# Attention and a mixture of experts on one core: expert outputs added by accumulating scatters, value products in pairs, block sums one visit later, first loads reordered

## The chip, the cores and the metric

The kernel runs on one core of one Trainium2 chip. The metric is the device time of one execution in microseconds (us). A matrix product of float32r operands with 512 moving columns is the unit of TensorE work here; an operation between float32 tiles of 512 columns is that of the other engines.

## The reference

`x` is (2, 2048, 512). After a layer norm without parameters, an attention and a mixture of experts both read `xn`, and the result is the sum of all three:

```python
xn = _layernorm(x, axis=-1)
# attention: 16 heads of 32, 2 heads of keys and values, causal
scores = jnp.einsum('bqkgd,bskd->bkgqs', Qg, K) / scale
attn = jax.nn.softmax(jnp.where(causal, -jnp.inf, scores), axis=-1)
out = jnp.einsum('bkgqs,bskd->bqkgd', attn, V).reshape(Bx, Tx, C) @ Wo + bo
# experts: 8 of width 352, the best 2 for each token, and a shared one of width 704
g = jax.nn.silu(jnp.einsum('td,edh->teh', x, w_gate)) * jnp.einsum('td,edh->teh', x, w_up)
routed = jnp.einsum('teh,ehd,te->td', g, w_down, comb)      # x here is xn
shared = jax.nn.silu(x @ sw_gate) * (x @ sw_up) @ sw_down
x = x + attention(xn) + routed + shared
```

`comb` holds the softmax weight of the two chosen experts of each token and zero elsewhere.

## The kernel before, in words

Every engine runs its own program; they meet at semaphores and, between four stages, at a barrier. A float32 product is made of three float32r products (high by high, high by low, low by high), so each operand is first split by ScalarE (the rounded part, names ending in `_h`) and VectorE (the remainder, `_l`).

1. **Projections and shared expert** (lines up to 780). Eight batches of 512 tokens. SP loads the weights in pieces through `raw`, three buffers; ScalarE and VectorE split them; TensorE makes queries, keys, values, the gate's logits, and the shared expert `hf`, whose low part `hT_l` is made by POOL. The shared expert's product `p_dn` begins when all five low parts of a batch are there. Queries, keys, `xn` and `y` (input plus shared expert) go to HBM. The last batch also works out where each token's two copies lie in a list of slots sorted by expert (`row_i`, `slot_of`), every expert's part filled up to whole tiles of 128.
2. **Attention** (lines 784 to 1326). Eight units (a batch entry and four heads), each cut into four blocks of 512 queries with 4, 8, 12 and 16 steps of 128 keys: 40 steps a unit, 320 in all. In a step TensorE makes the scores of four heads (`p_sc`, three banks, L1274), ScalarE takes their exponentials (`probs`, L1137), and TensorE multiplies them with the values in four column groups of 32 (`weigh`, `p_o`, L1289). Beside this, "pieces" (`p_prep`, two banks, L1252) make the same scores with queries on the partitions for a later block, from which VectorE takes each row's maximum (`chunk_max`, L1171, L1174, L1181); the maxima reach the query tile by eight small DMAs (`set_max`). How many pieces stand beside a step is set by a planner; `layout` sets their order within it. POOL adds the exponentials of the full steps of a block into `prob_sum` (L1093); at the block's end `sums` (L1302, L1307) multiplies the four diagonal steps and `prob_sum` by ones. POOL also scatters the token numbers to their slots. SP loads the queries of all eight first blocks before it sends the first maxima.
3. **Routed experts** (lines 1329 to 1582). 72 tiles of 128 slots, one after another. POOL gathers a tile's rows of `xn` (`xg`, two buffers), TensorE transposes them (`p_xr`, L1551), all engines split weights and activations, and the tile's output leaves `p_yr` by a copy of ScalarE to `ye` (L1493), which SP stores to `slot_out_scratch`. The order within TensorE's visit `t` is: transpose of the hidden tile `t - 1`, gate and up products of `t`, transpose of the input `t + 1`, down products of `t - 1`. ScalarE's visit ends like this:

```python
if after:
    xT_hi(t + 1)
    weights_gu(t + 1, e, REST)
if here:
    weights_dn(t)          # waits for the down products of tile t - 1
if before:
    act.wait_ge(y_done, t)
    act.activation(ye[:], p_y[:], ACT.Copy).then_inc(y_out, 1)      # tile t - 1
```

4. **Output** (lines 1585 to 1726). 32 tiles of 128 tokens: twelve products with the output weights, to which VectorE adds `y` and the two expert outputs, gathered by POOL (`got`, L1657) and weighted (L1701, L1707).

Of the kernel before, what the change touches and what calls it, by code (L numbers as in the profile page):

```python
# [6 lines left out]
ACT = mybir.ActivationFunctionType  # L7
# [5 lines left out]
P = 128  # L13
# [4 lines left out]
def layer_kernel(nc, x, Wq, bq, Wk, bk, Wv, bv, Wo, bo, gate_w, w_gate, w_up, w_down,  # L18
# [13 lines left out]
    SLOT_TILES = 2 * B * T // P + E  # L32
# [16 lines left out]
    xn_d = dram("xn_scratch", (TILES * P, D))  # L49
    qT_d = dram("q_columns_scratch", (2, D, B * T))  # L50
    kT_d = dram("k_columns_scratch", (2, KV, B * T))
    y_d = dram("y_scratch", (TILES, P, D))
    slot_d = dram("slot_token_scratch", (SLOT_TILES * P, 1), I32)
    ys_d = dram("slot_out_scratch", (SLOT_TILES * P, D))
    at_d = dram("attention_scratch", (B * GROUPS, P, T))
    ys_t = ys_d.rearrange("(t p) d -> t p d", p=P)
# [19 lines left out]
    with outer:  # L76
# [7 lines left out]
        slot_of = keep("slot_of", [P, 2, TILES], I32)  # L84
        token = keep("token", [P, TILES], I32)
        row_i = keep("row_i", [P, 2, 2, TILES], I32)
        weight_of = keep("weight_of", [P, 2, TILES])
        expert_of = keep("expert_of", [P, SLOT_TILES], I32)
        slot_token = keep("slot_token", [P, SLOT_TILES], I32)


        with ExitStack() as ctx:
# [14 lines left out]
            raw = sb("raw", [P, 3, GU])  # L107
# [28 lines left out]
            def table(piece, at):  # L136

                return raw[:, piece, at:at + TILES * E].rearrange("p (t e) -> p t e", e=E)

            TE = TILES * E  # L140
            score, tmp, both = table(0, 0), table(0, TE), table(0, 2 * TE)
            chosen = raw[:, 0, 3 * TE:5 * TE].rearrange("p (c t e) -> p c t e", c=2, e=E)
            left = table(1, 0)
# [5 lines left out]
            zero_slots = sb("zero_slots", [P, SLOT_TILES], I32)  # L149
# [3 lines left out]
            owner = xs[:, 0:2, :].rearrange("p a n -> p (a n)")[:, 0:E * SLOT_TILES].rearrange(  # L153
                "p (e s) -> p e s", e=E)
# [12 lines left out]
            gu_lo_pool = sem("gu_lo_pool")  # L167
# [39 lines left out]
            def _(sp):  # L207
# [5 lines left out]
                def load_raw(piece, parts):  # L213

                    if piece < 2 * DK + 1:
                        wait(sp, raw_read, piece - 2)
                    else:
                        sp.wait_ge(gu_lo_pool, piece - 2 * DK)
# [15 lines left out]
                for c in range(0, SC, 2):  # L234
                    parts = [((0, D), sw_down[c * P:(c + 1) * P, :])]
                    if c + 1 < FULL:
                        parts += [((D, 2 * D), sw_down[(c + 1) * P:(c + 2) * P, :])]
                    else:
                        parts += [((D, 2 * D, 0), sw_down[FULL * P:HS, :]),
                                  ((D, 2 * D, S_REST), sw_down[FULL * P:HS, :])]  # L240
# [1520 lines left out]
```

## Time and profile before

| | us |
|---|---|
| median of three runs (2497.02 to 2507.7) | 2503.48 |
| the profiled execution, its own time | 2506.19 |
| its span, from the first to the last instruction | 2503.8 |
| TensorE busy in the span | 2221.7 (89%) |
| VectorE, ScalarE, POOL busy | 1566.9, 1246.2, 1178.7 |
| mean granted clock of TensorE, as a share of full | 0.941 |

The span runs from the first instruction to the last; the 2.4 us beside it lie around the program. Busy time of TensorE counts pipelined products that overlap, so a busy share is no share of its peak. The stages end at about 583, 1838 and 2373 us.

### The profile page before, as it was taken

The page shows a single profiled execution, that of the slowest core. Times are in us where ns is not written, and L with a number is a line of the kernel's source. Part 1 is how long each engine was busy: PE and PEld are TensorE (multiplying, and loading weights), DVE is VectorE, ACT ScalarE, POOL GpSimd, SP SyncE. Part 2 cuts the span into 40 slices and gives each one's busy share as a digit, 9 for nine tenths or more (in the row PEclk, how much of TensorE's full clock was granted, in tenths as well). Part 3 has the DMA queues.
Part 4 walks back from the last instruction along what each step waited for, and adds up shares of the span by engine and source line. Part 5 has one row for each costly group of instructions (what it writes and reads, how often), then busy time and mean ns, then how long its engine had stood idle before and what let it go on. Part 6 is the DMA issues. An engine that isn't in the chain of part 4 may idle for free. (4 is left out here: it accounts for less than half of the span.)

```text
span 2503.8 us, 38737 instructions
## 1 busy us (share of the span) xinstructions
PE 2221.7 (89%) x12420; PEld 1559.1 (62%) x12420; DVE 1566.9 (63%) x2826; ACT 1246.2 (50%) x2349; POOL 1178.7 (47%) x608
## 2 busy tenths in 40 slices
PE   5999999993988998989899898989746999999887
PEld 4777777772554555545455454545335999999765
DVE  3333333343776675767677676756046999999777
ACT  3221222220345554645566464556536999999721
POOL 3111111110258596778959596786741222222166
PEclk9999999996689999999999999989977999999999
DMA  6322232226001102101210200000064222222299
GB/s 194 106 93 89 88 101 93 80 72 151 13 18 35 35 19 48 35 18 35 48 35 19 52 18 22 6 9 10 10 220 140 79 78 75 78 79 78 79 349 319
DMA packets 122761, 195.52 MB, mean 78 GB/s; under 512 B 23856, under 2 KB 48432, under 8 KB 122256
## 3 DMA queue, kind: packets, MB, share of 16 engines
q1 hardware_dynamic: 104768, 149.49, 20.0%
q0 software_dynamic: 13264, 36.04, 4.6%
q10 hardware_dynamic: 4608, 8.39, 0.9%
q8 instruction: 75, 1.23, 0.2%
q14 instruction: 46, 0.38, 0.1%
HBM read 121.95 MB, written 71.37 MB: 77 GB/s over the span
## 5 line engine op out<-in xcount | busy, mean ns | idle before, releaser
L1093 POOL TENSOR_TENSOR prob_sum<-prob_sum,probs 128x2048 f32<-128x2048 f32 x168 | 768.6, 4575 | 346.1 <-ACT probs L1137 331.1
L1137 ACT ACTIVATE probs<-p_sc 128x512 f32<-128x512 f32 (+3 forms) x1184 | 564.5, 529 | 453.9 <-PE p_sc L1277 290.8
L1274 PE MATMUL p_sc<-q_stack,keys 98*128 98x512 f32 (+3 forms) x1280 | 476.5, 407 | 33.1 <-DMA q_stack<-max_T 30.3
L1252 PE MATMUL p_prep<-keys,q_stack 96*128 96x512 f32 (+3 forms) x1280 | 401.7, 398 | 59.1 <-DVE chunk_max L1171 24.3
L1274 PEld LDWEIGHTS p_sc<-q_stack,keys 98*128 98x128 f32 x1280 | 235.8, 194 | 320.5 <-ACT probs L1137 226.4
L1171 DVE TENSOR_REDUCE chunk_max<-p_prep 128x1 f32<-128x1024 f32 x256 | 304.0, 1217 | 91.6 <-PE p_prep L1252 91.4
L1174 DVE CUSTOM_DVE_ANT_0 masked_scores<-p_prep,masked_tail 128x640 f32<-128x640 f32 (+3 forms) x256 | 253.5, 1020 | 124.4 <-PE p_prep L1252 124.2
L1252 PEld LDWEIGHTS p_prep<-keys,q_stack 96*128 96x128 f32 x1280 | 231.1, 201 | 126.7 <-DVE chunk_max L1171 42.2
L1289 PE MATMUL p_o<-probs,v_all 128*32 128x512 f32 (+3 forms) x2368 | 282.3, 550 | 0.4 <-ACT probs L1137 0.4
L1509 DVE TENSOR_TENSOR gu_lr<-w_gu,gu_hr 128x704 fp32r<-128x704 f32 x288 | 243.2, 886 | 15.0 <-issue 11.0
L1458 ACT ACTIVATE gu_hr<-w_gu 128x704 fp32r x288 | 210.7, 783 | 3.4 <-PE p_ur L1569 2.4
L341 POOL TENSOR_TENSOR hT_l<-hf,hT_h 128x512 fp32r<-128x512 f32 x40 | 51.5, 1288 | 334.6 <-ACT hT_h L402 334.6
L1420 POOL COPY index<-slot_token 128x1 int32 (+1 forms) x72 | 38.1, 529 | 338.9 <-PE p_xr L1551 196.1
L1181 DVE CUSTOM_DVE_ANT_0 masked_scores<-p_prep,masked_tail 128x128 f32<-128x128 f32 (+3 forms) x256 | 112.9, 486 | 63.2 <-PE p_prep L1252 63.1
L691 PE MATMUL p_out<-xT_h,gu_h 128*128 128x512 f32 x352 | 140.4, 399 | 0.0
L691 PE MATMUL p_out<-xT_h,gu_l 128*128 128x512 f32 x352 | 139.5, 396 | 0.0
L691 PE MATMUL p_out<-xT_l,gu_h 128*128 128x512 f32 x352 | 139.5, 396 | 0.0
L1518 DVE TENSOR_TENSOR dn_lr<-w_dn,dn_hr 128x512 fp32r<-128x512 f32 (+1 forms) x216 | 135.7, 684 | 2.6 <-ACT dn_hr L1466 2.4
L1213 DVE STREAM_TRANSPOSE sum_T<-p_prep 128x512 f32<-128x512 f32 x32 | 22.9, 717 | 173.1 <-PE p_prep L1307 164.3
L1466 ACT ACTIVATE dn_hr<-w_dn 128x512 fp32r (+1 forms) x216 | 120.5, 622 | 20.3 <-PE p_yr L1582 20.3
L617 DVE TENSOR_TENSOR hf<-p_out,act_g 128x512 f32<-128x512 f32 (+1 forms) x48 | 33.1, 691 | 147.0 <-PE p_out L691 137.4
L1277 PE MATMUL p_sc<-masked_below_diagonal,ident_r 128*128 128x128 f32 x512 | 122.8, 246 | 0.0
(201 smaller groups left out, 4153.7 us busy)
## 6 DMA issues: line engine op xcount, KB each, us to landing
q_stack<-q_columns_scratch SPq DMA_DIRECT2D x96, 256.0 KB, 4.8
slot_out_scratch<-ye SPq DMA_DIRECT2D x72, 256.0 KB, 2.0
xs<-in_L_attn_x SPq DMA_DIRECT2D x8, 1024.0 KB, 7.8
xn_scratch<-xn SPq DMA_DIRECT2D x8, 1024.0 KB, 5.2
q_columns_scratch<-qT_h SPq DMA_DIRECT2D x32, 256.0 KB, 2.0
q_columns_scratch<-qT_l SPq DMA_DIRECT2D x32, 256.0 KB, 2.0
xr<-in_L_attn_x SPq DMA_DIRECT2D x32, 256.0 KB, 2.9
y_scratch<-y_sb SPq DMA_DIRECT2D x32, 256.0 KB, 2.0
```

Source lines behind the costliest of these rows:

```text
L691: ins = pe.matmul(dst, w_(c), x_[:, c, :], start=(c == 0 and j == 0), stop=(c == DK - 1 and j == 2))
L1093: pool.tensor_tensor(prob_sum[:, b % 2], prob_sum[:, b % 2], probs_of(g), ALU.add).then_inc(added, 1)
L1137: act.activation(probs_of(g)[:, h_, q0:QB], p_sc[:, n % SC_BANKS, q0:QB], ACT.Exp, scale=SCALE).then_inc(exp_done, 1)
L1171: dve.tensor_reduce(chunk_max[:, b % 2, at:at + 1], bank, AX.X, ALU.max).then_inc(x_read, 1)
L1174: dve.tensor_tensor_reduce(out=masked_scores[:, n % 2, 0:cols], in0=bank[:, 0:cols], in1=mask[:, 2 * QB - cols:2 * QB], scale=1.0, scalar= ...
L1252: return pe.matmul(bank[:, at:at + cols], q_stack[0:KROWS, u % 2, qb, h_, t * P:(t + 1) * P], k_[:, k0:k0 + cols], start=True, stop=True)
L1274: ins = pe.matmul(bank[:, q0:QB], keys[:, u // 2 % 2, kt * P:(kt + 1) * P], q_stack[:, u % 2, qb, h_, q0:QB], start=True, stop=full(g))
L1277: ins = pe.matmul(bank[:, q0:q0 + P], ident_r[:], above_r[:], start=False, stop=True)
L1289: ins = pe.matmul(p_o[h_ * DH:(h_ + 1) * DH, q0:QB], v_, probs_of(g)[:, h_, q0:QB], start=(kt == 0), stop=end_of_block(g))
L1458: act.activation(gu_h[:, c], w_gu[:, bass.ds(e, 1), c].rearrange("p a b n -> p (a b) n"), ACT.Copy).then_inc(gu_hi, 1)
L1509: dve.tensor_tensor(gu_l[:, c], w_gu[:, bass.ds(e, 1), c].rearrange("p a b n -> p (a b) n"), gu_h[:, c], ALU.subtract).then_inc(gu_lo, 1)
L1518: dve.tensor_tensor(dn_l[0:r, c, :], w_dn[0:r, bass.ds(e, 1), c, :].rearrange("p a n -> p (a n)"), dn_h[0:r, c, :], ALU.subtract).then_inc ...
```

## The change

- **Routed experts.** There is no `slot_out_scratch`. The slot list carries the routing weight beside the token number, ScalarE's copy to `ye` (two buffers now) multiplies by it, and POOL adds the tile into `y_scratch` by an indirect DMA with an addition (`give`). It waits for the tile's `ye` and for the `give` before it. Gathers take their index straight from the slot list. 71 tiles instead of 72.
- **Output.** No gathers and no weighting: one addition per tile. The output weights are loaded and split in four parts.
- **Attention.** `layout` now treats steps in pairs: both value products of a pair stand together, behind three scores of the step that follows. `sums` stands two steps later. The last full step of a block is summed by TensorE and not added by POOL. The four small operations of `fin` are other instructions. The first keys and queries are loaded during the projections into the space of `raw`; two query blocks are loaded before the first maxima are sent and the other loads after.
- **Projections.** ScalarE's and VectorE's first splits are interleaved with the first products, the shared expert's down weights are loaded later, two of POOL's splits go to VectorE, the wait for the low parts of `hf` is one per part, and the statistics of the next batch are taken two at a time.

```diff
@@ attention @@
-                if full(g) and not head_of_block(g):
+                if full(g) and full(g + 1) and not head_of_block(g):
                     adds += 1
...
             def layout(g):
-                mine = BESIDE[g]
-                cut = [len(mine) * j // 3 for j in range(4)]
-                out_ = []
-                for j in range(3):
-                    out_ += [("piece", a) for a in mine[cut[j]:cut[j + 1]]]
-                    if g + 1 < NG:
-                        out_.append(("scores", j))
-                out_.append(("weigh", g))
-                if end_of_block(g):
-                    out_.append(("sums", block_of(g)))
-                if g + 1 < NG:
-                    out_.append(("scores", 3))
-                return out_
+                even = g - g % 2
+                mine = BESIDE[even] + BESIDE[even + 1]
+                cut = [len(mine) * j // 5 for j in range(6)]
+                gap = [[("piece", a) for a in mine[cut[j]:cut[j + 1]]] for j in range(5)]
+                next_ = [("scores", h_) for h_ in range(HG)] if g + 1 < NG else [("none", 0)] * HG
+                if g == even:
+                    out_ = next_[0:2] + gap[0] + next_[2:3] + gap[1] + next_[3:4] + gap[2]
+                else:
+                    out_ = next_[0:1] + gap[3] + next_[1:2] + gap[4] + next_[2:3]
+                    out_ += [("weigh", g - 1), ("weigh", g)]
+                    if g > 2 and end_of_block(g - 2):
+                        out_.append(("sums", block_of(g - 2)))
...
+                    out_ += next_[3:4]
...
-                    for j, g in enumerate(range(last - 4, last)):
+                    for g in range(last - 5 if more else last - 4, last):
...
-                load_k(0)
-                for b in range(2 * NQB):
+                load_q(1)
+                load_q(2)
+                set_max(0)
+                for b in range(3, 2 * NQB):
                     load_q(b)
                 load_k(1)
-                set_max(0)
@@ routed experts @@
-                with sp.Fori(0, SLOT_TILES) as t:
-                    sp.wait_ge(y_out, t + 1)
-                    sp.dma_start(tile(ys_t, t), ye[:]).then_inc(y_stored, 16)
...
-                    pool.tensor_copy(index[:, k:k + 1], slot_token[:, bass.ds(t, 1)]).then_inc(index_set, 1)
-                    wait_apart(pool, index_set, t + 1, passed)
-                    pool.indirect_dma_start(xg[:, k], None, xn_d, bass.IndirectOffsetOnAxis(index[:, k:k + 1], 0)
-                                            ).then_inc(gathered[k], 16)
...
+                def gather(t):
+
+                    wait(pool, xT_done, t - 1)
+                    pool.indirect_dma_start(xg[:, t % 2], None, xn_d, bass.IndirectOffsetOnAxis(slot[:, t, 0:1], 0)
+                                            ).then_inc(gathered[t % 2], 16)
+
+                def give(t):
+
+                    pool.wait_ge(y_out, t + 1)
+                    wait(pool, y_stored, 16 * t)
+                    pool.indirect_dma_start(y_d, bass.IndirectOffsetOnAxis(slot[:, t, 0:1], 0), ye[:, t % 2], None,
+                                            compute_op=ALU.add).then_inc(y_stored, 16)
+
+                gather(0)
+                gather(1)
+                for t in range(SLOT_TILES):
+                    if t + 2 < SLOT_TILES:
+                        gather(t + 2)
+                    give(t)
+                pool.wait_ge(y_stored, 16 * SLOT_TILES)
...
-                        act.activation(ye[:], p_y[:], ACT.Copy).then_inc(y_out, 1)
+                        act.activation(ye[:, 1 - k], p_y[:], ACT.Copy, scale=slot_weight[:, bass.ds(t - 1, 1)]
+                                       ).then_inc(y_out, 1)
@@ output @@
-                    dve.tensor_tensor(acc[:, s_, 0, :], p_a[:, s_], y_in[:, k], ALU.add).then_inc(acc_step, 1)
...
-                    dve.scalar_tensor_tensor(out=acc[:, s_, 2, :], in0=got[:, k, 1, :], scalar=w[1],
-                                             in1=acc[:, s_, 1, :], op0=ALU.mult, op1=ALU.add).then_inc(out_done, 1)
...
+                    dve.tensor_tensor(acc[:, k, :], p_a[:, t % 2], y_in[:, k], ALU.add).then_inc(out_done, 1)
@@ projections @@
-                        if t == 0:
-                            pe.wait_ge(h_lo, FULL * (i + 1))
                         for c in range(FULL):
+                            if t == 0:
+                                pe.wait_ge(h_lo, FULL * i + c + 1)
```

**POOL at the start of the routed experts.** A copy of an index and a gather are one tile. Before, the first three tiles:

```order
L1414 MEMSET h_r 128x32
L1420 COPY index<-slot_token 128x1
L1422 DMA xg<-xn_scratch,index 128x512 [waits index_set]
L1420 COPY index<-slot_token 128x1
L1422 DMA xg<-xn_scratch,index 128x512 [waits index_set]
L1420 COPY index<-slot_token 128x1 [waits gathered0,xT_done_r]
L1422 DMA xg<-xn_scratch,index 128x512 [waits index_set]
```

Now (`y_scratch<-ye` is the adding scatter, `give`):

```order
L1462 MEMSET h_r 128x32
L1466 DMA xg<-xn_scratch,slot_token_and_weight 128x512 x2
L1466 DMA xg<-xn_scratch,slot_token_and_weight 128x512 [waits xT_done_r]
L1473 DMA y_scratch<-ye,slot_token_and_weight 4224x512 [waits y_out_r]
L1466 DMA xg<-xn_scratch,slot_token_and_weight 128x512 [waits xT_done_r]
L1473 DMA y_scratch<-ye,slot_token_and_weight 4224x512 [waits y_stored_r,y_out_r]
```

From the third gather on, a `give` now stands in POOL's order between one gather and the next: the gather of tile `t + 2` stands behind the `give` of tile `t - 1`.

**TensorE in full steps of a long block.** `p_sc` are scores, `p_prep` pieces (two products each), `p_o` value products (four heads). Before, one step and the start of the next:

```order
L1274 MATMUL p_sc<-q_stack,keys 128x512 [waits exp_done] x2
L1252 MATMUL p_prep<-keys,q_stack 128x512 [waits x_read]
L1252 MATMUL p_prep<-keys,q_stack 128x512
L1274 MATMUL p_sc<-q_stack,keys 128x512 [waits exp_done]
L1252 MATMUL p_prep<-keys,q_stack 128x512 [waits x_read]
L1252 MATMUL p_prep<-keys,q_stack 128x512
L1274 MATMUL p_sc<-q_stack,keys 128x512 [waits exp_done]
L1289 MATMUL p_o<-probs,v_all 32x512 [waits exp_done]
L1289 MATMUL p_o<-probs,v_all 32x512 x3
L1274 MATMUL p_sc<-q_stack,keys 128x512 [waits exp_done] x2
```

Now, the end of a pair and the larger part of the next:

```order
L1340 MATMUL p_o<-probs,v_all 32x512 [waits exp_done]
L1340 MATMUL p_o<-probs,v_all 32x512 x3
L1340 MATMUL p_o<-probs,v_all 32x512 [waits exp_done]
L1340 MATMUL p_o<-probs,v_all 32x512 x3
L1325 MATMUL p_sc<-q_rest,k_early 128x512 [waits exp_done] x4
L1303 MATMUL p_prep<-k_early,q_rest 128x512 [waits x_read]
L1303 MATMUL p_prep<-k_early,q_rest 128x512
L1325 MATMUL p_sc<-q_rest,k_early 128x512 [waits exp_done]
L1303 MATMUL p_prep<-k_early,q_rest 128x512 [waits x_read]
L1303 MATMUL p_prep<-k_early,q_rest 128x512
L1325 MATMUL p_sc<-q_rest,k_early 128x512 [waits exp_done]
L1303 MATMUL p_prep<-k_early,q_rest 128x512 [waits x_read]
```

Two scores and then pieces followed each value product; now four scores in a row follow two value products, and the four pieces of two steps stand close together, one score apart.

**SP at the start of attention.** Loads of keys, of queries, and the eight small DMAs of the first maxima (`max_T`). Before:

```order
L1035 DMA keys<-k_columns_scratch 32x2048 x3
L1027 DMA q_stack<-q_columns_scratch 32x4x512 x24
L1035 DMA keys<-k_columns_scratch 32x2048 x3
L1047 DMA q_stack<-max_T 1x16x32 [waits max_done]
L1047 DMA q_stack<-max_T 1x16x32 x7
```

Now:

```order
L1072 DMA q_rest<-q_columns_scratch 32x4x512 x6
L1092 DMA q_early<-max_T 1x16x32 [waits max_done]
L1092 DMA q_early<-max_T 1x16x32 x7
L1072 DMA q_rest<-q_columns_scratch 32x4x512 x15
L1080 DMA k_other<-k_columns_scratch 32x2048 x3
```

Six loads instead of thirty stand ahead of the first maxima.

## Rows read from the trace of the kernel before

**Rows 1.** Stages: length, busy us (and instructions) per engine, granted clock, DMA share, GB/s.

```profile
core 0: us, PE busy (x) PEld busy (x) DVE busy (x) ACT busy (x) POOL busy (x), PEclk, DMA share, GB/s
583.00:1838.00 1255.00, 1091.63 (x6848) 604.45 (x6848) 787.54 (x1506) 635.72 (x1313) 873.18 (x269) 0.92 0.13 31
1838.00:2373.00 535.00, 493.64 (x2880) 457.10 (x2880) 476.01 (x720) 454.07 (x793) 111.14 (x143) 0.96 0.32 103
2373.00:2504.00 131.00, 99.91 (x384) 73.19 (x384) 90.48 (x129) 22.02 (x33) 82.36 (x96) 0.92 0.97 328
```

**Rows 2.** Waits of TensorE in the routed experts: us in total, times, longest.

```profile
PE p_yr L1582 <- DVE hT_lr L1529: 26.5, 2, 23.5
```

**Rows 3.** TensorE in a late visit of the routed experts: start, us, instruction.

```profile
2335.03 0.60 PE L1551 MATMUL p_xr<-ident,xg 128*128 128x128 f32 x4
...
2341.80 0.60 PE L1551 MATMUL p_xr<-ident,xg 128*128 128x128 f32 x4
```

**Rows 4.** ScalarE in the same visit.

```profile
2339.46 0.58 ACT L1493 ACTIVATE ye<-p_yr 128x512 f32<-128x512 f32 x1
```

**Rows 5.** POOL: release by TensorE in that visit; a second indirect DMA in the output stage.

```profile
2335.88 0.56 POOL L1420 COPY index<-slot_token 128x1 int32 x1 [4.46 <-PE p_xr L1551]
...
2375.57 0.95 POOL L1657 DMA_INDIRECT got<-slot_out_scratch,index_c  x1 [0.30 <-issue]
```

**Rows 6.** The gathered tile `xg`: from issue to landing, over 72 gathers.

```profile
DMA to landing us min/median/max: 3.2/3.4/10.3
```

**Rows 7.** TensorE in the projections, 0.3 and 1.8 us after a wait: start, us.

```profile
85.50 0.40 PE L775 MATMUL p_dn<-dn_l,hT_h 128*128 128x512 f32 x1
...
87.03 0.63 PE L775 MATMUL p_dn<-dn_h,hT_h 128*128 128x512 f32 x1
```

**Rows 8.** TensorE in attention: sums, then a value product, each with its successor.

```profile
1695.09 2.35 PE L1302 MATMUL p_prep<-probs,ones_v 128*32 128x512 f32 x32
1697.37 0.73 PE L1274 MATMUL p_sc<-q_stack,keys 98*128 98x512 f32 x2
...
1704.83 1.06 PE L1289 MATMUL p_o<-probs,v_all 128*32 128x512 f32 x8
1705.82 0.74 PE L1274 MATMUL p_sc<-q_stack,keys 98*128 98x512 f32 x2
```

**Rows 9.** Scores in a row in the last block of attention.

```profile
1773.07 0.97 PE L1274 MATMUL p_sc<-q_stack,keys 98*128 98x512 f32 x3
1774.26 0.50 PE L1274 MATMUL p_sc<-q_stack,keys 98*128 98x512 f32 x1 [0.22 <-ACT probs L1137]
```

**Rows 10.** Pieces close together: TensorE's first and third; VectorE's reductions of them.

```profile
1691.94 0.69 PE L1252 MATMUL p_prep<-keys,q_stack 96*128 96x512 f32 x2
...
1693.94 0.74 PE L1252 MATMUL p_prep<-keys,q_stack 96*128 96x512 f32 x2 [0.38 <-DVE chunk_max L1171]
...
1692.66 3.49 DVE L1171 TENSOR_REDUCE chunk_max<-p_prep 128x1 f32<-128x1024 f32 x3 [0.41 <-PE p_prep L1252]
```

**Rows 11.** ScalarE's exponentials two steps apart, in a block of 16 steps.

```profile
1337.36 2.11 ACT L1137 ACTIVATE probs<-p_sc 128x512 f32<-128x512 f32 x4 [0.82 <-PE p_sc L1274]
...
1343.19 2.11 ACT L1137 ACTIVATE probs<-p_sc 128x512 f32<-128x512 f32 x4 [0.82 <-PE p_sc L1274]
```

**Rows 12.** Waits of TensorE in attention: us in total, times, longest.

```profile
PE p_prep L1307 <- POOL prob_sum L1093: 65.2, 14, 14.7
PE p_sc L1274 <- DMA q_stack<-max_T: 30.3, 2, 22.3
...
PE p_prep L1252 <- DMA q_stack<-q_columns_scratch: 13.9, 1, 13.9
```

**Rows 13.** POOL's additions in attention: busy us, mean ns, idle before.

```profile
L1093 POOL TENSOR_TENSOR prob_sum<-prob_sum,probs 128x2048 f32<-128x2048 f32 x168 | 768.6, 4575 | 346.1 <-ACT probs L1137 331.1
```

**Rows 14.** Waits of TensorE in the projections: us in total, times, longest.

```profile
PE p_dn L775 <- POOL hT_l L341: 14.3, 8, 2.0
...
PE p_out L691 <- DVE qT_l L593: 6.0, 1, 6.0
```

More of the change, by code:

```diff
@@ L701, in gu_ready @@
                 def gu_ready(c):
[L702 removed]
+                    return gu_lo, c + 1
                 def gate(i):
@@ L809, in layer_kernel, with keys, queries @@
             SC_BANKS = 3
+            def keys(u):
+                return (k_early, k_other)[u // 2 % 2]
+            def queries(b):
+                n = b % (2 * NQB)
+                return q_rest[:, n - 1] if n else q_early
             p_sc = ctx.enter_context(nc.psum_tensor("p_sc", [P, SC_BANKS, QB], F32))
@@ L1043, in set_max @@
                         for j in range(4):
-                            row = q_stack[KROWS + half:KROWS + half + 1, u % 2, qb]
+                            row = queries(b)[KROWS + half:KROWS + half + 1]
                             dst = row.rearrange("a h (t j q) -> a (h t) j q", j=4, q=DH)[:, :, j, :]
@@ L1128, in weights @@
                             before = OWNER[TAKEN_AT[g] - RING]
-                            if full(before):
+                            if before in ADDED_BY:
                                 act.wait_ge(pv_done, before + 1)
@@ L1299, in sums @@
                     more = full(block_start(b))
-                    for j, g in enumerate(range(last - 4, last)):
+                    for g in range(last - 5 if more else last - 4, last):
+                        q0 = q_first(g)
                         for h_ in range(HG):
-                            ins = pe.matmul(bank[h_ * DH:(h_ + 1) * DH, j * P:QB], ones[:],
-                                            probs_of(g)[:, h_, j * P:QB], start=(j == 0), stop=(j == 3 and not more))
+                            ins = pe.matmul(bank[h_ * DH:(h_ + 1) * DH, q0:QB], ones[:],
+                                            probs_of(g)[:, h_, q0:QB], start=(g == last - (5 if more else 4)),
+                                            stop=(g == last - 1 and not more))
                     if more:
@@ L1326, in _ @@
                             sums(a)
+        passing.close()
         with ExitStack() as ctx:
@@ L1688, in _ @@
-                lower(0, 0)
-                def body(t, k):
-                    if not (isinstance(t, int) and t + 1 == TILES):
-                        lower(t + 1, (k + 1) % RING)
-                    s_ = k % 2
+                    dve.tensor_tensor(at_l[:, t % 2], at[:, t % RING], at_h[:, t % 2], ALU.subtract
+                                      ).then_inc(at_lo, 1)
+                for g in range(GROUPS):
+                    dve.wait_ge(wo_hi, g + 1)
+                    dve.tensor_tensor(wo_l[:, g, :], wo[:, g, :], wo_h[:, g, :], ALU.subtract).then_inc(wo_lo, 1)
+                    if g == 0:
+                        lower(0)
```

364 lines of the change are left out of this document (175 added, 189 removed).

## The prediction

> **What bounds the kernel now.** I read the stages first [rows 1], then what TensorE waits for in each [rows 2, 12, 14], then single visits. TensorE is the engine of the path in all stages but the last. In the routed experts it is busy 494 of 535 us, and from visit to visit it is never free: the transposes of one tile's input stand at 2335.03, those of the next at 2341.80, so a visit takes 6.77 us [rows 3], and 72 of them 487 us. The other 48 us are the start, the end, and one wait of 23.5 us [rows 2]. In attention it is busy 1092 of 1255 us; what it loses lies at the first maxima, and at block ends, where it waits 65.2 us in 14 places for POOL's sums [rows 12]. The output stage has its DMA engines busy 97% of 131 us and TensorE 100 us [rows 1]: there the transfers bound. The granted clock is 0.92 to 0.96 of full in these stages [rows 1], because after waits TensorE runs at 1.2 GHz, the lower of its two levels, for a while: 1.8 us after a wait of 2 us the same product takes 0.63 us that took 0.40 just before [rows 7, 14].
>
> **Projections: -32.** The order of the first splits takes away the wait of 6.0 us for a query's low part [rows 14]: -6. The wait for all five low parts of `hf` occurs in each of eight batches, 14.3 us together [rows 14]; waiting for one part at a time lets the first products run while POOL makes the last part, three products per part: -14. After each of these waits about eight products run at 0.63 instead of 0.40 [rows 7]: 7 x 8 x 0.23 = 13, of which I take 12. Loads, splits and POOL's work that move lie beside products. They cost nothing as long as the down weights are there before the first down product; if they are late, the first batch waits some us once.
>
> **Start of attention: -20.** TensorE waits 13.9 us for the first queries and 22.3 us for the first maxima, which stand behind thirty loads [rows 12]. The early tiles leave only VectorE's two fills of ones ahead of the first piece; I take 4 us off the first wait. Six loads instead of thirty precede the maxima, and their own eight issues remain: I take 16 us off the second. The other loads are needed blocks later.
>
> **Block sums: -65.** An addition of POOL takes 4.575 us [rows 13]. In the longest block there are 11 of them, 50 us, while its 12 full steps take about 2.9 us each (5.83 us for two [rows 11]) and the sum is asked for at the end of step 16, some 47 us in, with POOL's other work still to be fitted. Now there are 10, 46 us, and the sum is asked for two steps later, 53 us in. I take 60 of the 65.2 us away, and 25 us for products at the lower clock behind fourteen waits (some eight of them at 0.2 us each, plus the sums themselves). Against it stands the last full step, which TensorE now sums: a value product of a full step takes 0.99 us to its successor and the sums over four steps of 1280 columns together 2.28 [rows 8]. Two such equations give 0.86 us per 512 columns and 0.13 for starting such a group; 24 blocks have a full step: +20.
>
> **Pairs: +126.** What the pair saves is one start of a column group per two steps: 0.13 us, and some 0.1 before it, on 160 pairs: -37. The Trainium skill ("TensorEngine Tiling (Array Packing)", Key Properties) says that changing the tiling mode drains TensorE; by that rule the pair gains those 37 us, and the trace agrees with the 0.13. But the new order has two waits of its own. First, after two value products ScalarE has nothing left, and four scores follow on three banks: the fourth waits for the first one's exponential. In the last block, where this order already occurs, it starts 1.19 us after the first [rows 9]; unhindered it would be 0.70. Second, the four pieces of two steps now follow at one score's distance. They share two banks, and the third starts 2.00 us after the first, because VectorE has to reduce that one [rows 10]; a reduction takes 3.49 / 3 = 1.16 us. Written out from the first score after the value products: fourth score 1.19, first piece 1.42, third 3.42, fourth 4.58 (one reduction later), a piece of 0.47 and a score of 0.23 behind it, two value products of 2 x 0.86 + 0.23: the pair ends at 7.2. With the narrower pieces of a long block (mean some 0.95 us) the same sum is 6.8, where the trace of before has 5.83 [rows 11]. So +1.0 us for a pair with four pieces; the new order has twelve such pairs in twenty, and for the eight with three or five I take +0.45: 16 us a unit, eight units, +126, the saving already inside. VectorE idles in that time, so nothing else covers it. Bounds: no new wait at all, -37; all twenty pairs at +1.2, +190.
>
> **Routed experts: +291.** The unused 72nd tile goes (-6.8), and so does the 23.5 us wait [rows 2]: there the store of `ye` stood behind the loads of the weights on SP, and it now goes through POOL. But look at what stands behind POOL's new wait. The gather of tile t + 2 stands behind the scatter of tile t - 1, which waits for that tile's `ye`. And `ye` of t - 1 comes after the transposes of tile t + 1 in the same visit. So each gather starts a visit later than now, and a loop closes: transposes of one input, down products, `ye`, scatter, gather, transposes of the next input. Its length is a sum of rows. From the transposes to the end of `ye`: 2339.46 + 0.58 - 2335.03 = 5.01 [rows 3, 4]. ScalarE's end to POOL's start: 0.25, as from TensorE (2335.63 to 2335.88) [rows 3, 5]. The scatter's instruction 0.95 and the gap to the next indirect DMA 0.30 [rows 5]. The gather from issue to landing 3.4 [rows 6]. Together 9.9 us, where a visit takes 6.77. Only if everything between `ye` and the transposes took 1.76 us would it be hidden; the gather's landing alone takes 3.2 at its shortest.
>
> Two things come on top, and the trace has neither. TensorE has 6.8 us of work and would wait some 3 us in each visit; after 2 us it ran at 1.2 GHz [rows 7, 14], and the transposes and nine down products inside the loop would then take up to 2.1 us more (nine at 0.23). I take 1.0. The gather's packets run behind the scatter's: nothing, or at most another landing, 3.4; since it is issued 1.25 us later and a plain gather lands in 3.4, I take 0.4. So 11.3 us a visit (9.9 to 15.4): 71 x 11.3 + 24 (start and end, 48 less the wait of 23.5) = 826, +291. A tile's scatter has a whole visit to land before the next is issued, so the wait between scatters costs nothing below 10 us.
>
> The Trainium skill ("Collectives: The Full Stack", The bandwidth ceiling) says that an addition in a DMA engine needs two source reads and so moved half the bytes per time; no row of before has an adding transfer. By that rule the scatter would stand longer ahead of the gather, and a visit would be nearer 12.5 us, the whole some 85 us more.
>
> **Output: -24, and the seam: +3.** Three transfers of a tile's 256 KB remain of five: 0.6 x 0.97 x 131 = 76 us of DMA, below TensorE's 100 [rows 1], which bounds then. With 7 us of start and end: 107. VectorE loses two operations per tile that nothing will wait for any more. The last scatter has to land ahead of the barrier: +3.
>
> **Sum.** -32 - 20 - 65 + 126 + 291 - 24 + 3 = +279 us on a span of 2503.8, beside which 2.4 us lie in the execution of 2506.19; the median of the runs, 2503.48, is 2.7 us below that, so I add to the median: **2782 us**.
>
> **The rivals.** (a) *The gather is not held up, and the kernel gets faster.* That needs less than 1.76 us from `ye` to the landed input; above that each 0.1 us costs 7 us. Then the experts take 71 x 6.77 + 24 = 505, -30 instead of +291, and the time is 2461. For it speaks only that two buffers of `xg` exist; against it the order of POOL's program and the 3.2 us [rows 6]. 0.08. (b) *The pairs gain, the loop stays.* If the waits of scores and pieces are covered, because VectorE's work spreads better than I wrote out, -37 replaces +126: 2619. For it speaks that the drain is real, and that before, too, pieces were close at times at little cost; against it rows 9 and 10. 0.22. (c) *Adding in HBM is slow.* If a scatter takes another 3.4 us ahead of the gather, the visit is 14.7 us, the experts 1068, the time 3024. It would show as gathers that land late and as waits of one scatter for the other. The trace has no adding transfer to speak against it. 0.10. The forecast: 0.60.
>
> **Range.** The forecast's own bounds are 9.9 to 13.2 us a visit and -37 to +190 for the pairs. Not both go to one side: 2590 to 2920 holds (b) and nearly all of the forecast, and leaves out (a) and (c). A difference of 0.5% is about what a measurement of this kernel can tell from none. Faster needs (a), or (b) with the loop at its shortest and every other term at its better end: 0.09; within 0.5%: 0.02; slower: 0.89.
>
> **What would show it.** In the experts the transposes stand 10 to 12 us apart, TensorE waits in front of each for the DMA of `xg`, POOL's gather follows its scatter within 1.3 us, and the scatter follows `ye` at once; the clock of the stage falls well below 0.96. In attention POOL's sums are hardly waited for, scores wait for exponentials once a pair, pieces wait for VectorE's reductions, and a pair in a long block takes 6.8 us. The output stage is at 107 us with TensorE full and the DMA share near 0.7. I am wrong if the transposes stay 6.8 us apart, or if the pairs are below 5.8 us.

## The result, and the profile after

The changed kernel takes 2879.51 us (median of four runs, 2878.14 to 2888.36), the kernel before 2504.59 on the same chip: a ratio of 1.151, with a 95% interval of 1.148 to 1.154. The profiled run has a span of 2877.2 us, 373.4 above that of before, and a mean granted clock of 0.890 where it was 0.941.

Stages are cut here at instructions of TensorE, alike in both traces: the end of the last `p_dn`, the first score, the end of the last block sum, the end of the last `p_yr`.

| stretch | before, us | after, us | difference | forecast |
|---|---|---|---|---|
| projections | 578.7 | 551.0 | -27.7 | -32 |
| start of attention | 44.9 | 25.5 | -19.4 | -20 |
| attention, from the first score | 1205.2 | 1202.8 | -2.4 | -65 + 126 |
| routed experts | 541.3 | 986.6 | +445.3 | +291 |
| output, with the seam | 133.7 | 111.4 | -22.3 | -24 + 3 |

The whole loss lies in the routed experts. The stages of after, in the columns of [rows 1] (attention, the visits of the experts, the output):

```profile
576.47:1779.30 1202.83, 1110.95 (x7024) 609.15 (x7024) 727.83 (x1496) 628.27 (x1312) 759.37 (x239) 0.97 0.13 29
...
1815.00:2737.00 922.00, 603.41 (x2681) 523.48 (x2680) 466.77 (x673) 429.41 (x739) 176.23 (x134) 0.75 0.24 48
...
2766.00:2877.00 111.00, 89.82 (x384) 73.83 (x384) 46.69 (x68) 22.99 (x37) 1.55 (x1) 0.91 0.80 239
```

In the experts TensorE is busy 603 of 922 us at a clock of 0.75, where it was busy 494 of 535 at 0.96 [rows 1]; every other engine is busy for about half of it or less. So something is waited for. What TensorE waits for in the whole span (us in total, times, longest), beside [rows 2, 12, 14]:

```profile
PE p_xr L1599 <- DMA xg<-xn_scratch,slot_token_and_weight: 340.0, 69, 16.7
PE p_prep L1303 <- DVE chunk_max L1218: 37.9, 101, 1.3
...
PE p_sc L1325 <- ACT probs L1184: 12.4, 56, 0.2
...
PE p_sc L1325 <- DMA q_early<-max_T: 8.5, 1, 8.5
...
PE p_out L722 <- ACT act_g L417: 7.3, 1, 7.3
...
PE p_prep L1360 <- POOL prob_sum L1139: 5.4, 1, 5.4
```

It waits 69 times for a gathered tile; the sums of POOL, 65.2 us in 14 places before [rows 12], are waited for once. One visit of the experts, on TensorE (beside [rows 3]):

```profile
2406.13 1.12 PE L1599 MATMUL p_xr<-ident,xg 128*128 128x128 f32 x4 [4.86 <-DMA xg<-xn_scratch,slot_token_and_weight]
2406.89 0.78 PE L1630 MATMUL p_yr<-dn_hr,hT_hr 128*128 128x512 f32 x1
2407.47 0.63 PE L1630 MATMUL p_yr<-dn_lr,hT_hr 128*128 128x512 f32 x1
...
2410.45 0.45 PE L1630 MATMUL p_yr<-dn_hr,hT_lr 96*128 96x512 f32 x1
...
2419.87 1.12 PE L1599 MATMUL p_xr<-ident,xg 128*128 128x128 f32 x4 [4.77 <-DMA xg<-xn_scratch,slot_token_and_weight]
```

The same visit on ScalarE (beside [rows 4]) and on POOL (beside [rows 5]); below, from issue to landing of the gathered tile, min, median and max (beside [rows 6]):

```profile
2411.04 1.67 ACT L1513 ACTIVATE dn_hr<-w_dn 128x512 fp32r x3 [1.81 <-PE p_yr L1630]
2412.62 0.67 ACT L1540 ACTIVATE ye<-p_yr,slot_token_and_weight 128x512 f32<-128x512 f32 x1
```

```profile
2413.56 1.59 POOL L1473 DMA_INDIRECT y_scratch<-ye,slot_token_and_weight  x1 [10.89 <-ACT ye L1540]
2415.46 1.00 POOL L1466 DMA_INDIRECT xg<-xn_scratch,slot_token_and_weight  x1 [0.30 <-issue]
```

```profile
DMA to landing us min/median/max: 4.0/4.2/7.8
```

Read them in the order of time and the loop closes: transposes at 2406.13, nine down products, most of 0.63 us (0.40 before), the copy to `ye` done at 2413.29, POOL's scatter at 2413.56 after 10.89 us of idling, the gather at 2415.46, the next transposes at 2419.87. That is 7.16 + 0.27 + 1.90 + 4.41 = 13.74 us, and the 68 visits from the transposes at 1813.10 to the last at 2747.41 take as much on average.

In attention, ScalarE's exponentials of one pair in a block of 16 steps (beside [rows 11]) and TensorE at the start of such a pair (beside [rows 9, 10]):

```profile
1295.05 3.04 ACT L1184 ACTIVATE probs<-p_sc 128x512 f32<-128x512 f32 x6 [5.56 <-PE p_sc L1325]
...
1301.79 3.04 ACT L1184 ACTIVATE probs<-p_sc 128x512 f32<-128x512 f32 x6 [1.69 <-PE p_sc L1325]
...
1308.52 2.56 ACT L1184 ACTIVATE probs<-p_sc 128x512 f32<-128x512 f32 x5 [1.69 <-PE p_sc L1325]
```

```profile
1294.51 0.97 PE L1325 MATMUL p_sc<-q_rest,k_early 98*128 98x512 f32 x3
1295.70 0.50 PE L1325 MATMUL p_sc<-q_rest,k_early 98*128 98x512 f32 x1 [0.22 <-ACT probs L1184]
1296.04 0.51 PE L1303 MATMUL p_prep<-k_early,q_rest 96*128 96x512 f32 x2
...
1297.62 0.74 PE L1303 MATMUL p_prep<-k_early,q_rest 96*128 96x512 f32 x2 [0.19 <-DVE chunk_max L1221]
```

From the scores of this pair with four pieces to those of the next it takes 6.74 us, and both waits that the prediction wrote out are there: the fourth score starts 1.19 us after the first, behind an exponential, and the third piece waits for a reduction.

### The profile page after: what moved, and what is told of

The parts are those of the page before. It is cut to its first block and busy times, and to the rows that moved or that the text cites. A ratio compares the mean times of both kernels' runs of the same rounds, so it can differ in the third digit from the quotient of the medians.

```text
span 2877.2 us, 37451 instructions
## 1 busy us (share of the span) xinstructions
PE 2371.5 (82%) x12572; PEld 1658.5 (58%) x12572; DVE 1489.5 (52%) x2790; ACT 1241.9 (43%) x2341; POOL 1057.5 (37%) x489
## 5 line engine op out<-in xcount | busy, mean ns | idle before, releaser
L1139 POOL TENSOR_TENSOR prob_sum<-prob_sum,probs 128x2048 f32<-128x2048 f32 x144 | 659.3, 4579 | 379.8 <-PE p_o L1340 351.4
L1473 POOL DMA_INDIRECT y_scratch<-ye,slot_token_and_weight x71 | 113.7, 1602 | 766.2 <-ACT ye L1540 766.2
L1599 PE MATMUL p_xr<-ident,xg 128*128 128x128 f32 x284 | 78.2, 430 | 340.0 <-DMA xg<-xn_scratch,slot_token_and_weight 340.0
L1325 PE MATMUL p_sc<-q_rest,k_other 98*128 98x512 f32 (+3 forms) x608 | 224.3, 410 | 16.8 <-ACT probs L1184 6.9
L1325 PE MATMUL p_sc<-q_rest,k_early 98*128 98x512 f32 (+3 forms) x608 | 221.9, 403 | 9.7 <-ACT probs L1184 5.5
L1303 PE MATMUL p_prep<-k_early,q_rest 96*128 96x512 f32 (+2 forms) x608 | 202.1, 417 | 31.6 <-DVE chunk_max L1218 20.5
L1303 PE MATMUL p_prep<-k_other,q_rest 96*128 96x512 f32 (+2 forms) x608 | 191.9, 397 | 25.6 <-DVE chunk_max L1218 17.3
L1325 PEld LDWEIGHTS p_sc<-q_rest,k_other 98*128 98x128 f32 x608 | 112.9, 192 | 112.4 <-issue 46.0
L1325 PEld LDWEIGHTS p_sc<-q_rest,k_early 98*128 98x128 f32 x608 | 112.9, 192 | 95.9 <-issue 48.6
L1303 PEld LDWEIGHTS p_prep<-k_early,q_rest 96*128 96x128 f32 x608 | 104.2, 201 | 90.8 <-DVE chunk_max L1218 45.4
```

The costliest lines, as they stand in the source:

```text
L1139: pool.tensor_tensor(prob_sum[:, b % 2], prob_sum[:, b % 2], probs_of(g), ALU.add).then_inc(added, 1)
L1303: return pe.matmul(bank[:, at:at + cols], q_[0:KROWS, h_, t * P:(t + 1) * P], k_[0:KROWS, k0:k0 + cols], start=True, stop=True)
L1325: ins = pe.matmul(bank[:, q0:QB], keys(u)[:, kt * P:(kt + 1) * P], queries(block_of(g))[:, h_, q0:QB], start=True, stop=full(g))
L1599: ins = pe.transpose(p_x[:, c, :], xg[:, k, c * P:(c + 1) * P], ident[:])
```

## The experiments

The theory: POOL works its program in order, the gather of tile t + 2 stands behind a scatter that waits for `ye` of the same visit, and this closes a loop of some 13.7 us around a visit that has 6.8 us of work. Its rivals: the adding transfers themselves are slow; or the pairs of attention are not what they were priced at.

| run | edit to the changed kernel | us, median | ratio to before, 95% |
|---|---|---|---|
| e1 | scatters one tile later | 2413.30 | 0.964 (0.962 to 0.966) |
| e2 | `ye` ahead of the weight splits | 2728.89 | 1.093 (1.088 to 1.099) |
| e3 | scatter without addition (leaves out the sum of the experts' outputs) | 2766.36 | 1.106 (1.104 to 1.108) |
| e4 | single steps | 2800.61 | 1.119 (1.117 to 1.121) |
| e5 | filler products in the wait | 2747.82 | 1.101 (1.098 to 1.103) |
| e6 | e1 and e4 | 2331.76 | 0.934 (0.932 to 0.935) |
| e7 | e1, pairs with spread pieces | 2323.35 | 0.930 (0.928 to 0.932) |
| e8 | e6, block sums as before | 2419.00 | 0.966 (0.962 to 0.970) |
| e9 | e7, POOL adds every full step | 2325.75 | 0.931 (0.929 to 0.932) |

The kernel before had medians of 2502.38 (e1 to e4), 2496.47 (e5 to e8) and 2500.34 (e9) beside them; a difference between runs of two such groups is uncertain by as much as these medians differ, up to 6 us.

**e1, the order of POOL alone.**

```diff
                     if t + 2 < SLOT_TILES:
                         gather(t + 2)
-                    give(t)
+                    if t >= 1:
+                        give(t - 1)
+                give(SLOT_TILES - 1)
```

> Edit: in POOL's program the scatter of tile t - 1 stands behind the gather of tile t + 2, where the changed kernel has the scatter of tile t there; nothing else is changed. Theory of the loop: a gather then waits for a scatter whose tile left TensorE a visit earlier, so the loop closes over two visits instead of one: (7.2 + 0.3 + 1.9 + 4.4) / 2 = 6.9 us, which is no more than TensorE's own work of 6.8. Transposes 6.8 to 7.0 us apart, the stage some 475 us shorter, the time 2405 (2390 to 2440). Rival, adding in HBM is slow: there are as many adding transfers as before, each beside a gather; visits stay above 9 us and the time above 2550.

Measured: 2413.30 us, 466 less. Transposes in e1, then POOL in the same stretch, then the stage in the columns of [rows 1]:

```profile
2245.41 0.60 PE L1601 MATMUL p_xr<-ident,xg 128*128 128x128 f32 x4
...
2252.15 0.60 PE L1601 MATMUL p_xr<-ident,xg 128*128 128x128 f32 x4
```

```profile
2244.08 1.99 POOL L1473 DMA_INDIRECT y_scratch<-ye,slot_token_and_weight  x1 [3.03 <-ACT ye L1542]
2246.37 1.41 POOL L1466 DMA_INDIRECT xg<-xn_scratch,slot_token_and_weight  x1 [0.30 <-PE p_xr L1601]
```

```profile
1820.00:2285.00 465.00, 459.50 (x2715) 424.60 (x2714) 448.11 (x680) 433.72 (x747) 226.38 (x135) 1.00 0.48 97
```

Visits of 6.74 us with no wait ahead of the transposes, and a clock of 1.00. The gather now follows the transposes that free its buffer, not `ye`. There are as many adding transfers as in the changed kernel, twice as dense in time, so their speed doesn't set the pace: the order did. The rival that adding is slow enough to bound falls.

**e2, the loop made shorter.**

```diff
-                    if here:
-                        weights_dn(t)
                     if before:
                         act.wait_ge(y_done, t)
...
+                    if here:
+                        weights_dn(t)
```

> Edit: in ScalarE's visit the copy to ye stands ahead of the three splits of the down weights (weights_dn) instead of behind them; nothing else is changed, POOL's order stays. Theory of the loop: the loop loses what lay between the last down product and the copy, 1.6 us of 13.74; visits of 12.1 to 12.2 us, 68 x 1.6 = 109 us less: 2771 (2755 to 2790). Rival, the adding transfers set the pace: the copy is not what is waited for, and the time stays within 15 us of 2880.

Measured: 151 us less, more than expected. Transposes, and the copy to `ye` in the first of these visits:

```profile
2240.83 0.97 PE L1599 MATMUL p_xr<-ident,xg 128*128 128x128 f32 x4 [2.83 <-DMA xg<-xn_scratch,slot_token_and_weight]
...
2252.44 1.11 PE L1599 MATMUL p_xr<-ident,xg 128*128 128x128 f32 x4 [3.12 <-DMA xg<-xn_scratch,slot_token_and_weight]
```

```profile
2245.38 0.69 ACT L1538 ACTIVATE ye<-p_yr,slot_token_and_weight 128x512 f32<-128x512 f32 x1 [1.59 <-PE p_yr L1630]
```

From the transposes to the end of `ye` 5.24 us, where it was 7.16, and the visit 11.61. The 1.6 us that were moved out are there; a further 0.3 comes from the last down products, which ran at the higher level again (0.39 us) after the shorter wait, and 0.2 from the gather. The direction and the place bear the loop out; the size missed because the shorter wait also gave back clock: the stage has 0.85 granted, where it had 0.75.

**e3, the addition alone.**

```diff
-                    pool.indirect_dma_start(y_d, bass.IndirectOffsetOnAxis(slot[:, t, 0:1], 0), ye[:, t % 2], None,
-                                            compute_op=ALU.add).then_inc(y_stored, 16)
+                    pool.indirect_dma_start(y_d, bass.IndirectOffsetOnAxis(slot[:, t, 0:1], 0), ye[:, t % 2], None
+                                            ).then_inc(y_stored, 16)
```

> Edit: the scatter writes instead of adding (the addition of the expert outputs to y is left out of the computation); POOL's order stays. Theory of the loop: only the scatter's instruction (1.59 us) and the gather's landing behind it (4.2 us) can shrink, at most to the 0.95 and 3.4 of a plain gather: visits of 12.3 to 13.7 us, time 2780 to 2880. Rival, adding in HBM is slow: visits fall below 9 us and the time below 2560.

Measured: 113 us less, just below the expected span; the rival's 2560 is far off. Transposes and POOL in e3:

```profile
2247.25 1.12 PE L1599 MATMUL p_xr<-ident,xg 128*128 128x128 f32 x4 [3.14 <-DMA xg<-xn_scratch,slot_token_and_weight]
...
2259.45 0.66 PE L1599 MATMUL p_xr<-ident,xg 128*128 128x128 f32 x4 [3.72 <-DMA xg<-xn_scratch,slot_token_and_weight]
```

```profile
2254.19 1.00 POOL L1473 DMA_INDIRECT y_scratch<-ye,slot_token_and_weight  x1 [9.25 <-ACT ye L1540]
2255.50 1.59 POOL L1466 DMA_INDIRECT xg<-xn_scratch,slot_token_and_weight  x1 [0.30 <-issue]
```

This visit is 12.20 us. By the parts of the chain: transposes to `ye` 6.67 (7.16 with the addition), scatter and gap 1.31 (1.90), gather to transposes 3.95 (4.41). So the loop stays without the addition, and adding costs some 1.5 us a visit in it: 0.6 as a longer instruction of POOL, 0.5 in the landing of the gather behind it, and the rest from the transposes to `ye`, with a granted clock of 0.85 in the stage instead of 0.75.

**e4, pairs undone.**

```diff
-                even = g - g % 2
-                mine = BESIDE[even] + BESIDE[even + 1]
...
-                    out_ += [("weigh", g - 1), ("weigh", g)]
...
+                mine = BESIDE[g]
+                cut = [len(mine) * j // 3 for j in range(4)]
...
+                for j in range(3):
+                    out_ += [("piece", a) for a in mine[cut[j]:cut[j + 1]]]
+                    if g + 1 < NG:
+                        out_.append(("scores", j))
+                out_.append(("weigh", g))
+                if g > 2 and end_of_block(g - 2):
+                    out_.append(("sums", block_of(g - 2)))
```

> Edit: attention's order has single steps again (one value product behind three scores, a third of a step's pieces ahead of each score); sums two steps later, the last full step summed by TensorE and everything else as in the changed kernel. If pairs cost what the prediction said (126 us), the time falls to some 2755; by the 6.73 us of a pair of the changed kernel beside 5.83 before, and half of that where a pair has three pieces, to 2790 (2750 to 2820). Rival, pairs are neutral and the late sums gained next to nothing: within 20 us of 2880.

Measured: 79 us less, inside the expected span, but less than either of the two sizes that were worked out for it. Value products of successive full steps of a long block in e4:

```profile
1254.80 1.06 PE L1339 MATMUL p_o<-probs,v_all 128*32 128x512 f32 x8
...
1257.74 1.06 PE L1339 MATMUL p_o<-probs,v_all 128*32 128x512 f32 x8
...
1260.62 1.06 PE L1339 MATMUL p_o<-probs,v_all 128*32 128x512 f32 x8
```

Two steps take 2.94 + 2.88 = 5.82 us where the pair took 6.74. From one block's copy to `o_raw` to the next, the block of 16 steps is 4.6 us shorter, that of 12 steps 3.7, that of 8 steps 1.0, that of 4 steps 0.7 to 1.9 (units four to six): some 11 us in these units, where 79 us over all eight are 10 a unit.

**e5, work added in the wait.**

```diff
                     if after:
+                        for _ in range(5):
+                            pe.matmul(p_fill[:], ident[:], v_all[:, 0:512 // KV, :].rearrange("p t c -> p (t c)"),
+                                      start=True, stop=True)
                         transpose_x(t + 1, 1 - k)
```

> Edit: the changed kernel with work added: ahead of the transposes of the next input, where TensorE waits some 4.8 us for the gather, it makes five products of 512 columns into a bank that nobody reads (0.86 us each at the higher level, 4.3 us). Theory that the lower level of the clock is part of the loop: TensorE no longer stands still, the transposes and nine down products inside the loop run at the higher level again, the loop is some 2 us shorter: visits of 11.6 to 12.1 us, time 2735 to 2765, so faster with more work. Rival, the lower clock costs nothing that counts because the DMA sets the pace: the added products vanish in the wait, or lengthen it: 2870 to 2950.

Measured: 132 us less, with more work. TensorE in e5, and the stage in the columns of [rows 1]:

```profile
2244.39 0.66 PE L1600 MATMUL p_xr<-ident,xg 128*128 128x128 f32 x4 [0.62 <-DMA xg<-xn_scratch,slot_token_and_weight]
2244.80 0.48 PE L1634 MATMUL p_yr<-dn_hr,hT_hr 128*128 128x512 f32 x1
2245.12 0.39 PE L1634 MATMUL p_yr<-dn_lr,hT_hr 128*128 128x512 f32 x1
...
2251.17 4.45 PE L1623 MATMUL p_fill<-v_all,ident 128*128 128x512 f32 x10
2255.79 0.66 PE L1600 MATMUL p_xr<-ident,xg 128*128 128x128 f32 x4 [0.17 <-DMA xg<-xn_scratch,slot_token_and_weight]
```

```profile
1815.00:2605.00 790.00, 759.35 (x3377) 543.21 (x3376) 463.99 (x677) 431.08 (x741) 204.02 (x134) 1.00 0.28 56
```

The granted clock is 1.00, the down products take 0.39 instead of 0.63, and this visit 11.40 us. So the lower level costs about 2 us a visit inside the loop of the changed kernel: the upper of the two bounds that the prediction gave, not the 1.0 that it took.

**e6, e1 and e4 together.**

> Edit: the scatters one tile later (as in the first run) and single steps in attention (as in the fourth) together. If both act apart, the gains add: 2413 - 79 = 2334 (2322 to 2346). Rival, one stage's gain was the other's wait, through the lateness of POOL or SP: above 2360.

Measured: 2331.76. The two gains add.

**e7, pairs with the pieces spread.**

```diff
-                cut = [len(mine) * j // 5 for j in range(6)]
...
+                cut = [len(mine) * j // 4 for j in range(5)]
...
-                    out_ = next_[0:2] + gap[0] + next_[2:3] + gap[1] + next_[3:4] + gap[2]
+                    out_ = gap[0] + next_[0:2] + gap[1] + next_[2:4] + gap[2]
...
-                    out_ = next_[0:1] + gap[3] + next_[1:2] + gap[4] + next_[2:3]
+                    out_ = next_[0:2] + gap[3] + next_[2:3]
```

> Edit: the scatters one tile later, and pairs as in the changed kernel, but with the pieces of a pair at four places with two scores between them, one of them among the four scores behind the value products. Theory that pairs lost through two waits of the order (four scores in a row for three banks, pieces one score apart for two banks): a pair is then bound by TensorE's own products, 8 x 0.23 + 4 x 0.47 + 2 x 0.86 + 0.2 = 5.6 to 5.7 us with four pieces, beside 5.83 with single steps: 2320 (2305 to 2335). Rival, two value products together cost by themselves: near the 2413 of the pairs as they were, at any rate above 2370.

Measured: 2323.35 us, 8 less than single steps and about 90 less than e1, whose pairs stand as in the change. A pair with four pieces in e7, from its value products to the next:

```profile
1214.97 1.92 PE L1340 MATMUL p_o<-probs,v_all 128*32 128x512 f32 x16
1216.83 0.50 PE L1325 MATMUL p_sc<-q_rest,k_early 98*128 98x512 f32 x1
...
1221.00 1.92 PE L1340 MATMUL p_o<-probs,v_all 128*32 128x512 f32 x16
```

Two value products take 1.86 us to their successor, twice the 0.99 of [rows 8] less 0.12: two value products together do cost less. But this pair, in a block of 12 steps, still takes 6.03 us, and five in the longest block take 5.6 to 6.2, not the 5.6 to 5.7 expected. So what the change lost on pairs, it lost through the order around them. The traces give both waits about the same weight: in attention TensorE stands idle for exponentials 18.1 us in e1 and 1.3 in e7, for VectorE's reductions 51.3 and 35.9. That is 32 of the 89 us by which e7's attention is shorter. Another 51 lie in TensorE's busy time (1117.8 and 1067.2 us), which hides part of each wait: the fourth score above waits 0.22 us and starts some 0.5 late. The two waits were not tried apart.

**e8, the price of the block sums.** `sums` stands directly behind its block's last value product, and POOL adds the last full step, as before the change; the rest is e6.

> Edit: scatters one tile later, single steps, and the block sums as before the change: directly behind a block's last value product, the last full step added by POOL. Against the kernel with single steps and late sums this is the price of the block sums alone. The prediction's term: 65 us more, 2399; by what attention gained with single steps (1205 us before, some 1126 after) up to 80 more, 2414. Rival, late sums are worth little and attention's gain has another cause (smaller operations for the maxima, the first loads): within 20 us of the kernel with late sums, 2334 to 2354.

Measured: 2419.00 us (2400.26 to 2420.13), 87 more than e6 and a little above both sizes expected. What TensorE waits for in attention, in e8:

```profile
PE p_prep L1357 <- POOL prob_sum L1136: 85.2, 14, 14.8
```

The wait of [rows 12] is back, in 14 places again, and longer by 20 us. The traces show how: from one block's copy to `o_raw` to the next, less the wait in between, TensorE takes 51.5 us for 16 steps in e8 and 53.8 before, and 38.1 and 39.1 for 12 (units three and four), while an addition of POOL takes 4.59 us as it did. TensorE asks for the sum earlier, and the waits grow by about as much, from 6.4 to 8.7 us and from 0.8 to 1.7. Which edit made these steps shorter no run shows.

**e9, the two halves of the sums.** POOL adds the last full step again; the sums stay two steps later.

> Edit: the kernel with scatters one tile later and spread pairs, but POOL adds the last full step of a block again, as before the change, and TensorE doesn't sum it; the sums stay two steps later. It parts the two halves of the block sums: if the two steps of delay alone cover POOL (11 additions of 4.58 us, 50 us, asked for some 52 us in), TensorE saves its 24 extra sums of 0.86 us: 2323 - 20 = 2303 (2298 to 2310). Rival, POOL is late without TensorE's help, because the last full step's exponentials come only four steps ahead of the end: a wait of 2 to 5 us in 16 to 24 blocks eats the 20 us or more: 2318 to 2380.

Measured: 2325.75 us against 2323.35; the intervals of the ratios overlap, so no difference is shown. The 2303 expected did not come; the time is the rival's, 2318 to 2380. In e9 TensorE waits for POOL eight times in attention:

```profile
PE p_prep L1360 <- POOL prob_sum L1139: 28.8, 8, 12.9
```

In e7 that wait was 7.1 us, once. The 20 us of products that TensorE saves go into 22 us of waits. The delay of two steps does most; the step that TensorE takes over is worth as much as it costs.

## Why the prediction was off, point by point

The mechanism of the loss was the one forecast, and it is shown: a loop through POOL's order (e1, e2). The forecast of +279 us against a measured +373 fails in the sizes of three terms. That the total still lies inside the stated 2590 to 2920 is in part luck: the experts came out 154 us above their forecast, and attention 63 us below; with attention as forecast the time would be some 2940.

- **Routed experts, +291 forecast, +445 measured.** The step "11.3 us a visit" was mis-sized; a visit is 13.74. Of the 2.4 us between, 1.15 is the lower clock: from the transposes to the end of `ye` it adds 2.15 to the 5.01 of before, where 1.0 was taken, and e5 gets 2.0 of it back. The scatter's instruction is 0.6: it was priced by a plain gather's 0.95 [rows 5] and takes 1.59. The gather from issue to transposes is 0.6: 4.41 instead of 3.8. The 68 visits that wait make some 165 us more; some 11 go the other way: the first visits were shorter than taken, and the stage of before has 541 us by the cut used here, where the prediction had 535. Two signs went beyond what the prediction named: the transposes stand 13.7 us apart instead of 10 to 12, and the gather follows its scatter by 1.90 us instead of 1.3. The bound of 13.2 that the prediction gave the visit in its range was too low; its sum of upper bounds was 15.4, and it had no row of an adding transfer.
- **The addition.** The Trainium skill ("Collectives: The Full Stack", The bandwidth ceiling) says of a ReduceScatter that its addition needs two source reads and so moves half the bytes per time. The trace agrees in direction for a scatter: an adding scatter lands in 4.9 us, the plain one of e3 in 2.8 (medians). The 85 us that the prediction set beside that rule were nearer to the 113 that e3 took off than the nothing in the sum.
- **Pairs, +126 forecast, +79 measured (e4).** Both waits came about, and the length of the pair that was written out was right (6.8 forecast, 6.74 measured). What was mis-sized is the mean over a unit: 16 us, where e4 gives 10. The +1.0 of one pair stood for all twelve with four pieces. In units four to six the eight pairs of a block of 16 steps lost 4.6 us together, the six of a block of 12 lost 3.7, so 0.6 each, and the six in blocks of 4 and 8 steps 2 to 3 us together.
- **The drain.** The Trainium skill ("TensorEngine Tiling (Array Packing)", Key Properties) says that changing the tiling mode drains TensorE. The trace agrees in direction: two value products together take 0.12 us less than apart (e7), where the prediction took 0.23. If all 160 pairs save that, it is an estimated 19 us of the 37 taken; with the waits that remain, e7 is 8 us faster than single steps (e6).
- **Block sums, -65 forecast, -87 measured (e8 against e6).** The wait that went away was sized by the 65.2 us of before; beside the rest of the change it is 85.2 (e8). The 20 us for TensorE's extra step were right in size: e9 saves them and loses 22 us in waits.
- **Attention together, +61 forecast, -2.4 measured.** The two terms by experiment give -87 + 79 = -8; the 6 us between are not resolved. They show in e8, too: with the old order of steps and sums its attention takes 1212.4 us, where it took 1205.2 before.
- **Projections, -32 forecast, -27.7 measured.** The waits for `hT_l` and nearly all of that for `qT_l` are gone [rows 14]. The condition that the prediction named came about: the down weights are late. ScalarE waits 6.3 us for them ahead of the first `act_g`, and TensorE 7.3 us for that.
- **Start of attention, -20 forecast, -19.4 measured; output with the seam, -21 forecast, -22.3 measured.** Of TensorE's two waits [rows 12] 8.3 and 8.5 us are left. In the output TensorE waits 18.3 us for its first operand and then bounds, with the DMA share at 0.80, where near 0.7 was expected.

Of the rivals, (a) becomes the truth as soon as POOL's order is changed: in e1 the experts' stage takes 516.3 us, 25 less than before, where (a) said 30. (b) held in part: pairs cost less than forecast, but did not gain. (c) held in part too: the addition is some 1.5 us of the visit.

Five versions beat both kernels, e1 and e6 to e9. The fastest by its median is e7: 2323.35 us, a ratio of 0.930 (0.928 to 0.932) to the kernel before; e9 is not told apart from it.

## What to carry to other kernels

When a store moves into the queue that also fetches inputs, write down for each fetch which computation stands ahead of it in that queue, and sum the loop that this closes; if it is longer than a visit's work, put the store one tile later. An engine that waits inside such a loop can also pay for its lower clock in it (2 us of 13.74 here, e5), so price a wait at both levels. Price a new order of one stage over whole blocks, since the one pair that was written out was not the mean, not even of its own block.

## What was not expected of the hardware

An adding indirect DMA holds POOL 1.59 us (median; the shortest 1.55), a plain scatter 1.00 (the shortest 0.97, e3), and its 128 rows of 2 KB land in 4.9 us instead of 2.8. These instructions also stretch: in e1, where VectorE is busy 448 of 465 us, adding scatters take POOL 2.00 us and gathers 1.38 instead of 1.00. How busy VectorE is does not account for it by itself: in e3 gathers take 1.58 us with VectorE busy 57% of the stage, and in the changed kernel 1.00 with 51%. The cause stays open. Filler work that keeps TensorE from standing still made a kernel some 130 us faster (e5).
